# A two-layer decoder: the experts' batches as three sequences and one, first loads reordered, attention operands moved by halves and quarters

## The diff under test

- `BATCHES` becomes (0, 1, 2) and (3): 31 tiles and 15 tiles, again 46 in all. The first ten tiles are the ones that may still run beside attention. The tables for routing move to the start of `pack`, over the gates' weights, to make room.
- The load of `lora` is issued fourth and not eleventh, and the plan knows of the first loads.
- The split of queries and keys goes by column half c, both operands together, and no longer by operand. An operand load of a piece waits for its half alone. Keys and queries of a piece are two steps, `("OP", u, g, o)`; a piece is a half (12 DMAs of 128 KB) in the first three kinds and a quarter (12 DMAs of 64 KB) in causal units, so a causal unit has 48 DMAs.
- The part of `SQ` that multiplies gate and input is a step of its own, `SG`, and the table `LAG` is another one.

```diff
-BATCHES = ((0, 1), (2, 3))
+BATCHES = ((0, 1, 2), (3,))
 TILES = [(2 * S * len(batch) - NE) // P + NE for batch in BATCHES]
 WEIGHT_SLOTS = 3
...
+def pieces(u):
+
+    return range(G) if kind_of(u) == CAUSAL else range(0, G, 2)
+
+
+def piece_of(u, g):
+    return max(i for i in pieces(u) if i <= g)
+
+
+def last_of_piece(u, g):
+    return max(i for i in range(G) if piece_of(u, i) == g)
+
...
+FIRST_LOADS = {"gates": 1.2, "x0": 2.4, "half": 0.1, "lora": 0.9, "pack": 6.2, "wa": 3.6, "ct": 2.4, "const": 0.6, "x1": 2.4, "k_rows": 0.9,
+               "one_rows": 0.3, "ffn": 9.4, "wo": 1.2, "x2": 2.4, "x3": 2.4}
...
+    first = [("IN", name) for name in FIRST_LOADS]
...
-        before += [("QK", u, 0, 0), ("QK", u, 0, 1), ("SL", u, 0), ("QK", u, 1, 0), ("QK", u, 1, 1), ("SL", u, 1)]
+        for c in range(NC):
+            before += [("QK", u, 0, c), ("QK", u, 1, c), ("SL", u, c)]
         before += [("VP", u, 0), ("VP", u, 1)]
-        ops += [("OP", u, 0), ("OP", u, 1)]
+        ops += [("OP", u, g, o) for g in pieces(u) for o in (1, 0)]
...
-LAG = {"EA": -1.1, "CA": 6.3, ("CA", 0): 0.3, ("CA", 1): -1.0, "FS": 0.8, "FZ": 5.0, "SO": -18.1, "OP": -1.0, ("OP",
...
-        s_alibi = [sem(f"alibi_{i}_loaded") for i in range(3)]
...
-        s_op = [sem(f"operands_of_half_{h}_loaded") for h in range(2)]
+        s_clamp = sem("clamp_loaded")
+        s_alibi = [sem(f"alibi_of_quarter_{g}_loaded") for g in range(G)]
+        s_op = [sem(f"operands_of_quarter_{g}_loaded") for g in range(G)]
...
-        def op_count(u, h):
-            return 16 * 2 * len(Q_PARTS) * (u + 1)
+        def op_ready(u, g):
+
+            mine = piece_of(u, g)
+            return s_op[mine], 16 * 2 * len(Q_PARTS) * sum(mine in pieces(v) for v in range(u + 1))
...
             sp.dma_start(pack[:, 0:GATES_END], ins["pack"][:, 0:GATES_END]).then_inc(s_gw, 16)
             sp.dma_start(xg[0], ins["x"][0]).then_inc(s_in[0], 16)
             sp.dma_start(half[:, :], ins["half"]).then_inc(s_const[1], 16)
+            sp.dma_start(lora, ins["lora"]).then_inc(s_lora, 16)
...
-            sp.dma_start(lora, ins["lora"]).then_inc(s_lora, 16)
...
                 elif kind == "OP":
-                    u, h = st[1:]
-                    sp.wait_ge(s_p2, nth("SL", u, 0))
-                    sp.wait_ge(s_p2, nth("SL", u, 1))
+                    u, g, o = st[1:]
+                    last = last_of_piece(u, g)
+                    sp.wait_ge(s_p2, nth("SL", u, g // 2))
                     if u:
-                        sp.wait_ge(s_t, nth("T", u - 1, 2 * h + 1, quads(u - 1) - 1, J - 1))
-                    heads = slice(H // 2 * h, H // 2 * (h + 1))
-                    for o, dst, slots in ((1, ks, K_PARTS), (0, qs, Q_PARTS)):
-                        for slot in range(len(slots)):
-                            sp.dma_start(dst[slot * HD:(slot + 1) * HD, heads, :], parts[:, o, slots[slot], h, :]).then_inc(s_op[h], 16)
-                    if u == NB:
-                        sp.dma_start(qs[Q_SLOPE:Q_SLOPE + 3, heads, :], ins["q_rows"][:, heads, :]).then_inc(s_alibi[h], 16)
+                        sp.wait_ge(s_t, nth("T", u - 1, last, quads(u - 1) - 1, J - 1))
+                    heads = slice(J * g, J * last + J)
+                    rows = slice(J * HD * (g % 2), J * HD * (last % 2 + 1))
+                    dst, slots = ((qs, Q_PARTS), (ks, K_PARTS))[o]
+                    for slot in range(len(slots)):
+                        sp.dma_start(dst[slot * HD:(slot + 1) * HD, heads, :], parts[rows, o, slots[slot], g // 2, :]).then_inc(s_op[g], 16)
+                    if u == NB and o == 0:
+                        sp.dma_start(qs[Q_SLOPE:Q_SLOPE + 3, heads, :], ins["q_rows"][:, heads, :]).then_inc(s_alibi[g], 16)
                 elif kind == "ML":
                     b, i = st[1:]
                     if i:
...
-                        for h in range(2):
-                            act.wait_ge(s_op[h], op_count(u - 1, h))
+                        for g in (2 * c, 2 * c + 1):
+                            act.wait_ge(*op_ready(u - 1, g))
...
-                    u, o = st[1:]
-                    act.wait_ge(s_f, nth("QK", u, o, 1))
-                    act.activation(parts[:, o, 1, :, :], rest[:, :, :], ACT.Copy).then_inc(s_p1, 1)
+                    u, c = st[1:]
+                    act.wait_ge(s_f, nth("QK", u, 1, c))
+                    act.activation(parts[:, :, 1, c, :], rest[:, :, :], ACT.Copy).then_inc(s_p1, 1)
...
-def by_heads(np, v):
-
-    a = v.reshape(v.shape[:-1] + (NC, H // NC, HD))
+def by_heads(np, v, a):
+
+    a = v.reshape(v.shape[:-1] + (len(pieces(NB * a)), -1, HD))
     return np.ascontiguousarray(np.swapaxes(a, -1, -2)).reshape(v.shape)
```

More of the change, by code:

```diff
@@ L94 @@
 ROUTE_COLS = _at
-XIN_AT = GATES_END + ROUTE_COLS
+XIN_AT = ROUTE_COLS
 GATHER_AT = XIN_AT + 2 * D
@@ L158, in streams @@
             before += [("GT", b, 1, 0), ("GT", b, 1, 1), ("DC", b), ("GT", b, 0, 0), ("GT", b, 0, 1), ("SQ", b), ("ST", b),
-                       ("SC", b), ("ZT", b), ("LS", b, 0), ("LZ", b, 0)]
+                       ("SG", b), ("SC", b), ("ZT", b), ("LS", b, 0), ("LZ", b, 0)]
         if a == ALIBI:
@@ L217, in streams @@
     kept += [("EA", e) for e in range(NE)]
-    return [kept, added, normed, ops, turned, values, recips, normal, loads, outs, mask, weights, rows, before, later, routes, sums, grouped,
+    return [first, kept, added, normed, ops, turned, values, recips, normal, loads, outs, mask, weights, rows, before, later, routes, sums, grouped,
             keys, score, quant, ffn, experts]
@@ L263, in parts_of, with loaded @@
     mm = 0.92
+    def loaded(*names):
+        return [(("IN", name), "SP") for name in names]
+    if kind == "IN":
+        return [("SP", 0.5, [], FIRST_LOADS[rest[0]])]
     if kind == "LP":
-        return [("PE", 2 * mm, side), ("ACT", 0.6, [])]
+        return [("PE", 2 * mm, side + loaded("lora")), ("ACT", 0.6, [])]
     if kind == "QM":
-        return [("DVE", 4.5, []), ("POOL", 4.0, [])]
+        return [("DVE", 4.5, loaded("ffn")), ("POOL", 4.0, [])]
     if kind == "QS":
@@ L276, in parts_of @@
         a, = rest
-        return [("DVE", 0.4, [(("WL", a), "SP")] if a else [])]
+        return [("DVE", 0.4, [(("WL", a), "SP")] if a else loaded("wa", "pack"))]
     if kind == "CL":
@@ L282, in parts_of @@
         b, gi, c = rest
-        return [("PE", mm, side), ("ACT", 0.6, [(("SC", b - 1), "DVE")] if b else [])]
+        return [("PE", mm, side + loaded("gates", f"x{b}")), ("ACT", 0.6, [(("SC", b - 1), "DVE")] if b else [])]
     if kind == "DC":
@@ L288, in parts_of @@
         b, = rest
-        return [("DVE", 3.1, [(("DC", b), "ACT"), (("GT", b, 0, 1), "ACT")])]
+        return [("DVE", 1.8, [(("DC", b), "ACT")])]
     if kind == "ST":
         b, = rest
-        return [("ACT", 1.4 + 2.6, [(("SQ", b), "DVE")])]
+        return [("ACT", 2.6, [(("SQ", b), "DVE")])]
+    if kind == "SG":
+        b, = rest
+        return [("DVE", 1.25, [(("GT", b, 0, 1), "ACT")])]
     if kind == "SC":
@@ L297, in parts_of @@
         b, = rest
-        return [("PE", 2 * mm, side + [(("SC", b), "DVE")]), ("ACT", 1.2, [])]
+        return [("PE", 2 * mm, side + [(("SC", b), "DVE")] + loaded("pack")), ("ACT", 1.2, [])]
     if kind == "LS":
@@ L331, in parts_of @@
         b, i = rest
-        return [("ACT", 1.9 + 1.3 * (i + 1), [(("UP", b, 4 * i + 3), "ACT")])]
+        return [("ACT", 1.7 + 0.6 * (i + 1), [(("UP", b, 4 * i + 3), "ACT")])]
     if kind == "DN":
@@ L344, in parts_of @@
         more = [(("WS", a), "DVE")] + ([(("CL", u), "SP")] if o and u and a in (WINDOW, MASKED) else [])
+        more += loaded("ct") if o and not u else []
         more += [(("LT", u), "ACT")] if o and a == CAUSAL else [(("TR", u, 1, 1), "ACT")]
-        room = [(("OP", u - 1, 0), "SP"), (("OP", u - 1, 1), "SP")] if u else []
+        room = [(("OP", u - 1, piece_of(u - 1, g), o), "SP") for g in (2 * c, 2 * c + 1)] if u else []
         return [("PE", (1 if o and a == CAUSAL else 2) * mm, side + more), ("ACT", 0.7, room), ("DVE", 0.65, [])]
     if kind == "SL":
-        u, o = rest
-        return [("ACT", 1.05, [(("QK", u, o, 1), "DVE")]), ("DVE", 1.15, [])]
+        u, c = rest
+        return [("ACT", 1.05, [(("QK", u, 1, c), "DVE"), (("QK", u, 0, c), "DVE")]), ("DVE", 1.15, [])]
     if kind == "VP":
@@ L355, in parts_of @@
         room = [(("V", u - 2, G - 1, quads(u - 2) - 1), "PE")] if u > 1 else []
-        return [("PE", (1 if a == CAUSAL else 2) * mm, side + more), ("DVE", 0.85, room)]
+        return [("PE", (1 if a == CAUSAL else 2) * mm, side + more), ("DVE", 0.8, room)]
     if kind == "OP":
-        u, h = rest
-        more = [(("T", u - 1, 2 * h + 1, quads(u - 1) - 1, J - 1), "PE")] if u else []
+        u, g, o = rest
+        last = last_of_piece(u, g)
+        more = [(("T", u - 1, last, quads(u - 1) - 1, J - 1), "PE")] if u else []
         more += [(("AL",), "SP")] if u == NB else []
```

(67 more changed lines are left out.)

## The program it belongs to

```python
x  = gated_scan(x)                                  # L0: two block-diagonal gates, linear recurrence over 512 tokens
x  = LN(x + attn(x, ctx, window 128))               # L0 cross-attention, 16 heads of 16
x  = LN(x + ffn_int8_lora(x))                       # L0 feed-forward, 256 -> 1024 -> 256
x  = LN(x + attn(x, x, alibi bias))                 # L1 self-attention
x  = LN(x + attn(x, ctx, mask, group weights))      # L1 cross-attention
x  = x + attn(rmsnorm(x), latent keys, causal)      # L1, unit "causal"
t  = rmsnorm(x)                                     # 2048 tokens of 256
top_v, top_i = top_k(t @ gate_w, 2)                 # of 8 experts
combine = scatter(softmax(top_v), top_i)
y  = sum_e combine[:, e] * (silu(t @ w1[e]) @ w2[e])   # 256 -> 512 -> 256
out = LN(x + y)
```

## The kernel as it stood

| measure | value |
|---|---|
| median of three runs | 1593.61 us (1591.8 to 1597.4) |
| profiled execution | 1598.4 us, span 1596.4 us |
| PE busy | 1456.8 us, 91% of the span |
| DVE busy | 1105.9 us, 69% |
| ACT busy | 755.1 us, 47% |
| chain that ended last | PE 61%, DVE 14%, issue 8%, SPq 6%, DMA 6% |

### Profiler output for the unedited kernel

How to read it: one execution, slowest core, us unless ns; L and a number is a source line. 1 busy time by engine, 2 the same in 40 slices (tenths; PEclk the granted TensorE clock), 3 DMA queues, 4 the chain that set the end, 5 groups by cost and what they waited for, 6 DMA issues and landing times.

```text
span 1596.4 us, 30269 instructions
## 1 busy us (share of the span) xinstructions
PE 1456.8 (91%) x10189; PEld 830.1 (52%) x10189; DVE 1105.9 (69%) x2504; ACT 755.1 (47%) x1434; POOL 135.0 (8%) x126
## 2 busy tenths in 40 slices
PE   5697999999999999999999999999999998899991
PEld 3365665755454644534343343433445455788990
DVE  3598756566665676688999999999667778242423
ACT  4354555454546454554444454444555555433330
POOL 1010101100010000000000000000000003003304
PEclk7798999999999999999999999999999999999996
DMA  6644846724504454252454154323554357587862
GB/s 199 82 68 55 105 70 109 93 70 55 105 20 52 80 106 68 43 80 71 65 100 80 33 102 75 45 33 46 58 65 53 45 65 165 171 312 249 272 204 89
DMA packets 119349, 154.13 MB, mean 97 GB/s; under 512 B 31746, under 2 KB 99714, under 8 KB 117250
## 3 DMA queue, kind: packets, MB, share of 16 engines
q1 hardware_dynamic: 116132, 143.80, 47.3%
q0 software_dynamic: 3072, 8.39, 1.5%
HBM read 73.23 MB, written 18.35 MB: 57 GB/s over the span
## 4 chain that ended last, share of the span: by engine, by line
PE 61%; DVE 14%; issue 8%; SPq 6%; DMA 6%; ACT 3%; POOL 1%; DVEq 0%; POOLq 0%; ACTq 0%
PE ps L1096 22%; PE ps L1287 7%; PE ps L1324 6%; DVE ps L1786 4%; PE ps L1252 3%; SPq L1002 3%; PE ps L1244 3%; PE ps L1190 2%; DMA of_expert<-parts 2%; DVE room_h L1817 2%; PE ps L1247 2%; PE ps L1294 2%; PE ps L1254 2%; PE ps L1286 2%; SPq L1033 2%
## 5 line engine op out<-in xcount | busy, mean ns | idle before, releaser
L1507 ACT ACTIVATE prob<-ps 128x512 f32<-128x512 f32 (+3 forms) x832 | 403.0, 551 | 267.5 <-PE ps L1287 150.5
L1790 DVE TENSOR_REDUCE mx<-ps 128x1 f32<-128x512 f32 (+3 forms) x512 | 280.9, 585 | 112.6 <-PE ps L1254 59.9
L1287 PE MATMUL ps<-of_expert 99*128 99x512 bf16 (+4 forms) x768 | 259.7, 360 | 8.1 <-DMA of_expert<-mrow 5.3
L1287 PEld LDWEIGHTS ps<-of_expert 99*128 99x128 bf16 (+1 forms) x768 | 74.6, 98 | 107.0 <-ACT prob L1507 32.3
L1574 POOL TENSOR_TENSOR rstd<-ve,half 128x4 f32<-128x4 f32 x28 | 28.4, 1016 | 1169.3 <-DVE ve L1719 848.8
L1324 PE MATMUL ps<-prob,va 128*32 128x512 f32 (+3 forms) x1024 | 114.0, 524 | 0.3 <-ACT oraw L1516 0.2
L1962 DVE SCALAR_TENSOR_TENSOR room_b<-room_b,ps 128x512 f32<-128x512 f32 x46 | 31.5, 687 | 116.6 <-ACT room_b L1542 116.6
L1247 PE MATMUL ps<-of_expert 96*128 96x512 bf16 x256 | 88.0, 386 | 10.4 <-DVE mx L1786 6.9
L1786 DVE CUSTOM_DVE_ANT_0 ps<-ps,room_a 128x512 f32<-128x512 f32 x128 | 86.0, 709 | 12.1 <-PE ps L1247 11.8
L1252 PE MATMUL ps<-of_expert 102*128 102x512 bf16 x256 | 91.4, 380 | 2.2 <-issue 0.9
L1786 DVE CUSTOM_DVE_ANT_0 ps<-ps,room_b 128x512 f32<-128x512 f32 x128 | 85.9, 709 | 1.9 <-PE ps L1247 1.8
(11 more groups left out here) (216 smaller groups left out, 2620.6 us busy)
## 6 DMA issues: line engine op xcount, KB each, us to landing
of_expert<-parts SPq DMA_DIRECT2D x384, 128.0 KB, 6.3
room_a<-in_w SPq DMA_DIRECT2D x38, 512.0 KB, 4.7
room_b<-in_w SPq DMA_DIRECT2D x18, 512.0 KB, 5.0
otc<-oraw SPq DMA_DIRECT2D x256, 32.0 KB, 2.0
sorted<-y SPq DMA_DIRECT2D x2, 2944.0 KB, 14.6
pack<-sorted SPq DMA_DIRECT2D x46, 128.0 KB, 3.2
expert_out<-room_b SPq DMA_DIRECT2D x46, 128.0 KB, 3.5
ct<-in_c SPq DMA_DIRECT2D x8, 512.0 KB, 4.7
```

The lines of the kernel that those rows point to most:

```text
L1287: i = pe.matmul(dst[:, lo:S], ks[0:rows, h, t], qs[0:rows, h, lo:S], start=(a != MASKED), stop=(a != CAUSAL and not fixed))
L1507: act.activation(prob[:, quad % PROBS, n, lo:S], key_bank(*st)[:, lo:S], ACT.Exp).then_inc(s_exp, 1)
L1790: i = dve.tensor_reduce(mx[:, slot, s, n:n + 1], src[:, 0:width], AX.X, ALU.max)
```

## Measured

Change in run time: +0.98%.

The new kernel takes 1611.18 us (median of ten runs, 1605.75 to 1613.22) against 1593.61 us for the kernel before (also ten runs in this comparison; one of them took 4964.38 us, which doesn't move the median); the ratio is 1.0098, with a 95% interval of 1.0079 to 1.0117. It is slower by one per cent, 17.6 us, where 13 us less had been forecast.

A forecast was written before the change was run, and what follows sets the result against it. PE was taken to bound the end; +12 us for the batches, -10 for earlier first scores and -15 for halves and quarters made -13 us, 1581 us, between 1564 and 1603.

The forecast's parts named there:

- The batches cost 12 us net: Batches of three and one: PE ends 24.6 us later, less about 3 us, and the tail is 10 us shorter; net +12 us.
- The first tile was put 59.2 us behind the norm of sequence 2: Start of the expert tiles: sequence 2's logits at 1362.6, some 10 us routing, 24 scatters in 30 us, first tile at 1409.
- All 46 tiles were priced at 3.73 us: Expert tiles on PE: they follow each other at 3.73 us, so the kernel before had done about 6.6 by 1409.
- Early lora and operands by their own half bring the first scores 10 us forward: Program start: lora stalled PE 8.8 us and first scores waited 9.7 us more, until 73.76; they should come 10 us earlier.
- 15 us from halves and quarters: Attention: smaller operand pieces shorten waits, 3 us for each of four causal units and 3 us for window units together.
- The prediction's rival: Causal units: 48 operand DMAs crowd SyncE's queue, the 15 us don't come, attention ends later; 1603 us; slower overall given 0.19.
- The tail loses 10 us: End of the program: the tail holds 8 gathers, not 16, one every 1.26 us, so 10 us less.

## Looking back

### Why the prediction was wrong

**The main cause.** With three sequences in the first batch no expert tile is ready while attention still runs, and PE stands nearly idle for 45 us between the last attention product (1353.1) and the first tile (1398.0): busy 22.1 us, half of it filler (matmuls whose result nobody reads), at a granted clock of 0.66. In the kernel before the first tile starts at 1363.9, while the last sequence's attention runs on to 1384.1, and PE was busy 40.7 of the same 45 us at the full clock. The old code given three sequences and one has the same hole, 47.3 us with PE busy 17.8. The new code with the batches put back to two and two, and a table of delays made for them, has none (the first tile starts at 1352.6, attention ends at 1356.1) and took 1587.6 us against 1611.2 us for the change. Two things differ between those two, the batches and the table. With the tables exchanged neither batching can be judged (the new code with pairs and the change's table took 1616.1 us, the old code with three and one and the old table 1663.0 us). That the batches open the hole is shown by these traces; that no table could make the change's batches as fast as pairs was not tried and is not shown.

**"The batches cost 12 us net": the step that failed most.** The forecast let PE end 21.6 us later by the batches, because the first tile must wait for sequence 2, and took 10 us off for a shorter tail. Put back, with their own table, they are worth 23.6 us. In the two traces, behind the norm of sequence 2 (the one that follows its last attention), they and all else that differs there cost 28.4 us: 40.0 up to PE's end, less 11.6 in the tail. The mechanism was named, the size was half. What was missed of the 40.0:

- The first tile was put 59.2 us behind the norm of sequence 2 (1409 against 1349.8) and came 64.9 us behind it: 5.7 us. The scatters with the landing and the tile's load had been priced right, 36.4 us against 37.0 measured. Routing had not: from the logits, which came 1.7 us earlier behind the norm than forecast, to the first scatter 10 us were forecast and 16.8 measured, of which 4.0 are VectorE's wait for the place counts, which stand behind attention on PE.
- All 46 tiles were priced at 3.73 us, the pace read from the end of the program. The first ten are confined to two PSUM banks. Beside attention their pace hid in the other work; now they run alone at 4.55 us, and ten intervals take 45.9 us where 37.3 had been counted: 8.6 us. With no tile confined to those banks, and the resident down weights used from the first tile on, the kernel took 1602.8 us, 8.4 us less, which measures it.
- The pause between the batches takes 13.3 us for three intervals, not 11.2, and the last tile 7.6 us from its start to PE's end, not 3.7. Both are the same in the kernel before, where they had been overlooked: the forecast put PE's end there at 1559.1, and it was 1561.0. So they make 2.1 + 3.9 - 1.9 = 4.1 us.

Together 5.7 + 8.6 + 4.1 = 18.4 us, the difference of 40.0 and 21.6. The forecast had divided the time that the kernel before had left at 1409 by 3.73 us and so let it have done 6.6 tiles by then; it had finished eight and begun a ninth.

**"Early lora and operands by their own half bring the first scores 10 us forward": right in kind, too small.** They come 14.5 us forward, at 59.24.

**"15 us from halves and quarters": failed in size.** The forecast took 3 us for each of four causal units and 3 us for the window units. The lead over the kernel before is 14.5 us at the first scores, 12.2 at the norm behind sequence 0's causal unit, 14.9 behind sequence 1's and 16.7 behind sequence 2's. The norms behind sequences 0 and 1 on POOL, before and new (the first row of each holds one more norm, that of another unit's input):

```profile
1211.77 1.98 POOL L1574 TENSOR_TENSOR rstd<-ve,half 128x4 f32<-128x4 f32 x2 [63.29 <-DVE ve L1723]
1282.01 1.01 POOL L1574 TENSOR_TENSOR rstd<-ve,half 128x4 f32<-128x4 f32 x1 [68.26 <-DVE ve L1723]
```

```profile
1199.59 2.01 POOL L1609 TENSOR_TENSOR rstd<-ve,half 128x4 f32<-128x4 f32 x2 [61.62 <-DVE ve L1760]
1267.11 1.01 POOL L1609 TENSOR_TENSOR rstd<-ve,half 128x4 f32<-128x4 f32 x1 [65.50 <-DVE ve L1760]
```

So two causal units gave 2.7 and 1.8 us, near the 3 that were taken, but on the way from the first scores to sequence 0's norm, where 6 us more had been forecast, 2.3 us were lost. That loss is no fixed property of the code: with pairs and their own table the lead at sequence 0's norm was 23.0 us. But this kernel kept of its 26.0 us at sequence 2's norm only 14.2 at PE's end, and by the medians it is 6.0 us faster than the kernel before. So of the 25 us forecast for everything but the batches 16.7 arrived at that norm in the change, and 6.0 at the end with the batches put back. The row that I had read, 16.5 of 20 us busy at a clock of 0.83, shows that PE had a gap there, not that the operands alone made it.

Against the quarters stands a new wait: PE's matmuls behind the row of maxima, a small DMA on SyncE's queue, waited 5.3 us in the kernel before and 16.4 us in the new one. The waits of PE, before and new (line waited for by whom: us in total, times, longest):

```profile
PE ps L1287 <- DMA of_expert<-mrow: 5.3, 7, 1.9
```

```profile
PE ps L1322 <- DMA of_expert<-mrow: 16.4, 9, 5.4
```

Of these 2.7 and 15.1 us fall into the causal units, the only ones sent by quarters. With pairs and their own table the wait is 18.1 us, and in the old code with three and one 2.2 us, so it isn't the batches' doing. Whether the 48 operand DMAs or the order makes it was not told apart: no kernel with halves in the causal units was run. The prediction's rival, SyncE's queue crowded so that the gain doesn't come, thus has this much behind it; but the time that it named, 1603 us, would have come about in another way, for its wider hole was to come from a late attention, and attention ended 31 us earlier than before.

**"The tail loses 10 us": near, 11.6 us.** Eight gathers fewer are 10.1 us.

**The sum.** Forecast +12 - 10 - 15 = -13 us; measured on the spans +28.4 - 14.5 - 2.2 = +11.7 us. By the medians it is +17.6 us: 23.6 for the batches with their table, less 6.0 for the rest. A single execution can lie some 5 us off its median, so terms of a few us in the spans are rough.

A remark on scatters: the Trainium skill, in the page "Perfetto Trace Analysis", section "DMA Instruction — SWDGE (GPSIMD)", says that such an instruction ends in the profile when its descriptors are written, not when the data has moved. This trace agrees: the last scatter of the first batch is 0.96 us long, and the chain counts 2.40 us from its start to its landing.

### What to carry to other kernels

Before making a batch larger so that the last one is smaller, ask what fills the bottleneck engine until the larger batch's first piece can start; the saving in the tail (11.6 us here) was paid for three times over (40.0 us) in front of it. A piece of work priced from a steady stretch must be priced again where it will run: ten tiles that had been hidden beside attention came 0.82 us each above that pace when they stood alone. A lead in the middle of a program isn't one at its end: with pairs the new code was 26.0 us ahead at sequence 2's norm and 6.0 us faster. And when a kernel's order comes from a tuned table, put one thing back only together with a table of its own: with the change's table pairs came out at 1616.1 us, with their own at 1587.6 us.

### What the runs showed of the hardware

The clock falls in the hole of 45 us ahead of the tiles and has to be won back: 0.66 granted on average from 1353 to 1398, with three blocks of 40 filler matmuls and PE busy 22.1 us in all. The first two groups of 16 matmuls for the experts, the same work, in PE's timeline of the new kernel:

```profile
1398.94 3.57 PE L1131 MATMUL ps<-room_b,room_a 128*128 128x128 f32 x16 [0.52 <-issue]
1402.35 0.38 PE L1397 MATMUL ps<-pack 128*128 128x128 f32 x2
1403.92 2.05 PE L1131 MATMUL ps<-room_b,room_a 128*128 128x128 f32 x16 [1.19 <-DVE room_b L1999]
```

3.57 us and then 2.05 us: the granted clock was 0.52 from 1398.9 to 1402.3, which is the lower of the two levels, 1.2 GHz, for nearly all of the first group, and 1.00 behind it, 2.4 GHz. The Trainium skill, in the page "TensorE: Matmul & The Clock Gate", section "What's actually happening", says that a gate passes some of the pulses according to how busy the engine has been; the rows agree: the group behind the idle stretch took 1.7 times as long as the same work behind a busy one.

GpSimd's queue couples sequences that have no data in common. In the change the first tile starts 64.9 us behind the norm of sequence 2. With the eight scatters of sequence 0 taken out, which stand ahead of the last sequence's norm, the queue waited 10.4 us at that norm and the first tile still came 64.7 us behind; with the eight of sequence 2 taken out, all of them behind the last norm, it came 61.2 us behind, where PE's own order held it.
